# Pair products stored group by group in a DLRM tower: where the stationary operand's neighbours lie in SBUF

## The chip, the cores and the metric

The kernel runs on one core of a Trainium2 chip. The metric is the device time of one execution in microseconds; the time before is the median of three runs. Engines are named as the profile names them: PE (TensorE; PEld is its weight load), DVE (VectorE), ACT (ScalarE), POOL (GpSimd) and SP (SyncE), the last three also issuing DMAs.

## What is computed

A batch of 512 rows looks up 26 embedding fields of 32 floats each. Two cross layers (CIN) without a nonlinearity between them are summed over the 32 embedding positions, joined with 16 dense features, and sent through three dense layers.

```python
e = stack([tbl_f[ids[:, f]] for f in range(26)], axis=1)          # 512 x 26 x 32
x1 = einsum('bik,bjk,hij->bhk', e, e, W1) + b1                    # 128 outputs
x2 = einsum('bik,bjk,hij->bhk', x1, e, W2) + b2
z = concat([x1, x2], axis=1).sum(-1)                              # 512 x 256
h = relu(concat([z, dense_ctx], 1) @ W_top1 + b_top1)             # 272 -> 512
h = relu(h @ W_top2 + b_top2)                                     # 512 -> 256
y = h @ W_top3                                                    # 256 -> 1
```

All operands are float32.

## The kernel before

The batch is cut into four tiles t of 128 rows. The sums over the embedding position are done first: for each row of the batch the kernel forms moments, sums over k of e_i e_i' e_j, and everything after that is linear in them.

**Gathers.** POOL issues one indirect DMA per field and tile (L294), 104 in one unbroken sequence that waits for nothing but the indices. Each tile's 26 gathers count on four semaphores, for the field ranges 0-12, 13-19, 20-23 and 24-25 (PARTS).

**PT and BD.** DVE turns the gathered fields by 32x32 blocks (L375, in `fields`), so that a partition holds (row of a group of four, embedding position) and a column holds a group g of four batch rows; there are NG = 32 groups. `PT` holds, for the two halves of the fields, the 13 fields, a column of ones and the 91 products of two fields of the half (L394 the squares, L396 the runs of n products): NS = 209 columns in all, stored `[P, NS, NG]`, so that one column's 32 groups are neighbours and the columns of one group lie 32 floats apart. `BD` holds the fields again, block-diagonally, for the other operand of the matmul; it is filled by DVE (L382: all of tile 0, then only the last two fields of each tile) and by ACT (L558, `block_diagonal`: the rest).

**Moments.** A unit is four groups of one half. For each group (L685) PE loads 105 or 104 columns of PT as the stationary operand and streams the 104 columns of BD past them; ACT then copies the unit's bank into CA or CB (L573). Tile t has 16 units, over a ring of four PSUM banks. The stationary operand is

```python
lo, m = ((0, MA), (PB, MB))[n // NB]
last = nc.tensor.matmul(bank[u % RING][0:m, i * Q * F:(i + 1) * Q * F],
                        PT[:, lo:lo + m, g], BD[t % 2][:, g, :], start=True, stop=True)
```

A first unit waits for the products of fields 0-12 (`pair_ok`), for the last two fields' part of BD (`bd_last`, after the tile's last gather), for ACT's part (`bd_ok`), and, since it uses the same banks, for the sums of the first dense layer of the tile before (`l1_sum`).

**After the moments.** SP moves parts of CA and CB to other partitions (L273) and gathers others into G4 (L237, L244; for the last tile POOL issues some). PE multiplies with prepared weights: L694 (52 instructions of the trace per tile), L703 (20) and L717 (10). ACT brings z to SBUF (L579, L581). The first dense layer (L728, L731) takes `wt1[:, i, c::C1]` with C1 = 4, every fourth column as one chunk c; DVE adds the dense part and clips (L420, L424). The second layer (L740) takes `wt2[:, i, c::C2]` with C2 = 2, the third is L748. The dense part `hd` is made once at the start (L638, L534, with the bias `bt1`).

**Order.** Each engine's order is written out by hand. On PE: preparation, moments of tile 0, weights that DVE's `add_cross` (L449 to L459) and `inner` (L471 to L496) make ready, the rest of tile 0; then for each further tile the dense layers of the tile before, the moments and the rest. ACT's order per tile is BD of fields 0-19, z of the tile before, BD of fields 20-23, the second layer's output, then the moments' copies. SP's and POOL's DMAs stand in their own queues; POOL's gathers stand ahead of anything else that it issues.

Of the kernel before, what the change touches and what calls it, by code (L numbers as in the profile page):

```python
# [5 lines left out]
def dlrm_cin_tower(nc, x, out):  # L6
# [85 lines left out]
    with ctx:  # L92
        def sb(name, shape, dt=fp32):
            return ctx.enter_context(nc.sbuf_tensor(name, shape, dt))
# [14 lines left out]
        D = late[:, 0:F * ND].rearrange("p (j n) -> p j n", n=ND)  # L109
        PT = sb("PT", [P, NS, NG])  # L110
        BD = [sb(f"BD{i}", [P, NG, Q * F]) for i in range(2)]
# [137 lines left out]
        def _(sp):  # L249
# [9 lines left out]
            sp.dma_start(wt1[:, :, :], x["W_top1"][0:2 * P, :].rearrange("(c p) o -> p c o", p=P)).then_inc(top_in, 16)  # L259
            sp.dma_start(wt2[:, :, :], x["W_top2"].rearrange("(p c) o -> p c o", c=C1)).then_inc(top_in, 16)  # L260
            sp.dma_start(wt3[:, :], x["W_top3"].rearrange("(p c) o -> p (c o)", c=C2)).then_inc(top_in, 16)
# [47 lines left out]
        def _(dve):  # L309
# [6 lines left out]

            nc.vector.memset(PT[:, ONE, :], 1.0)
            for i in range(2):
# [42 lines left out]
            def side(t, lo):  # L361

                half = int(lo >= HF)
                base = half * PB
                return PT[:, base + (EA, EB)[half]:base + (EA, EB)[half] + HF, :], base, half

            def fields(t, p):

                lo, hi = PARTS[p:p + 2]
                e, base, half = side(t, lo)  # L370
                a, b = lo - half * HF, hi - half * HF
                dve.wait_ge(gathered[t][p], 16 * (hi - lo))
                if t and p < 2:
                    dve.wait_ge(c_ps, UNITS * (t - 1) + NB * (half + 1))
                nc.vector.transpose(e[:, a:b, :].rearrange("p f g -> p (f g)"),  # L375
                                    E[:, t, lo:hi, :].rearrange("p f k -> p (f k)")).then_inc(e_ok, 1)

                if t == 0 or hi == F:
                    dve.wait_ge(e_ok, t * NPART + p + 1)
                    for q in range(Q):  # L380
                        rows = slice(q * K, (q + 1) * K)
                        last = nc.vector.tensor_copy(BD[t % 2][rows, :, q * F + lo:q * F + hi],  # L382
                                                     e[rows, a:b, :].rearrange("p f g -> p g f"))
                    if hi == F:
                        last.then_inc(bd_last, 1)

            def products(t, p, end):

                lo, hi = PARTS[p], PARTS[end]
                e, base, half = side(t, lo)  # L390
                a, b = lo - half * HF, hi - half * HF
                dve.wait_ge(e_ok, t * NPART + end)
                sq = base + SQ[half]
                last = nc.vector.tensor_tensor(PT[:, sq + a:sq + b, :], e[:, a:b, :], e[:, a:b, :], ALU.mult)  # L394
                for n in range(max(a, 1), b):
                    last = nc.vector.tensor_tensor(PT[:, base + off(n):base + off(n) + n, :], e[:, 0:n, :],  # L396
                                                   e[:, n:n + 1, :].to_broadcast([P, n, NG]), ALU.mult)
                last.then_inc(pair_ok, 1)
# [112 lines left out]
        def _(act):  # L511
            act.dma_start(wt1d[:, :], x["W_top1"][2 * P:, :]).then_inc(wt1d_in, 16)
            act.dma_start(bt1[:, :], x["b_top1"].rearrange("(p c) -> p c", c=C1)).then_inc(bt1_in, 16)

# [31 lines left out]
            def block_diagonal(t, first=0, end=NPART - 1):  # L546
# [4 lines left out]
                for p in range(first, end):  # L551
# [4 lines left out]
                    for q in range(Q):  # L556
                        rows = slice(q * K, (q + 1) * K)
                        last = nc.scalar.copy(BD[t % 2][rows, :, q * F + c + lo:q * F + c + hi],  # L558
                                              PT[rows, e + lo:e + hi, :].rearrange("p f g -> p g f"))
                if end == NPART - 1:  # L560
# [57 lines left out]
        def _(pe):  # L618
            def fill(plan, first):
                for n, (kind, j) in enumerate(plan, first):  # L620
# [13 lines left out]
                    elif kind == "hd":  # L634
                        if j == 0:
                            pe.wait_ge(prep_sb, 1)
                            pe.wait_ge(wt1d_in, 16)
                        last = nc.tensor.matmul(ps[:, 0:T * P], wt1d[:, j::C1], dT[:, :], start=True, stop=True)  # L638
                    elif kind == "D":
# [28 lines left out]
            def moments(t, first=0, end=UNITS):  # L668
# [5 lines left out]
                for n in range(first, end):  # L674
# [8 lines left out]
                    for i in range(GP):  # L683
                        g = (n % NB) * GP + i
                        last = nc.tensor.matmul(bank[u % RING][0:m, i * Q * F:(i + 1) * Q * F],  # L685
                                                PT[:, lo:lo + m, g], BD[t % 2][:, g, :], start=True, stop=True)
                    last.then_inc(c_ps, 1)
# [35 lines left out]
            def layer1(t):  # L723
# [3 lines left out]
                for c in range(C1):  # L727
                    nc.tensor.matmul(bank[c][:, 0:P], wt1[:, 1, c::C1], z[:, 1, :], start=True, stop=False)  # L728
                pe.wait_ge(z1_ok, t + 1)
                for c in range(C1):  # L730
                    nc.tensor.matmul(bank[c][:, 0:P], wt1[:, 0, c::C1], z[:, 0, :], start=False,  # L731
                                     stop=True).then_inc(l1_ps, 1)
# [72 lines left out]
```

## Time and profile before

| what | value |
|---|---|
| median of 3 runs | 211.63 us (211.52 to 211.83) |
| span of the profiled execution, first to last instruction | 209.1 us |
| the median less that span (lies around the instructions) | 2.5 us |
| PE busy, PE weight load busy | 186.2 us, 176.7 us |
| POOL busy | 113.5 us |
| ACT busy | 109.2 us |
| DVE busy | 91.2 us |

For the profiled execution the page gives its span; no time around it is listed for it alone, so the table sets the median against it. The trace counts a float32 matmul as two instructions with a weight load each: the 256 matmuls of L685 are 512 there.

How to read the rows further down: in the chain of waits a row is start, length, engine, tile, line and how many instructions in a row; the chain is followed back from the last instruction. In the timeline a row is start, length, engine, line, operation, shapes, count and, in brackets, the idle time ahead of it and what ended it. In the groups a row has the sum of busy time and the mean of one in ns. In the table of stretches the columns are the stretch and its length, busy time (instructions) of PE, PEld, DVE, ACT and POOL, then the granted TensorE clock as a share of full speed, the share of the DMA engines and GB/s.

### The profile page before, as it was taken

To read this page: it belongs to the slowest core of one execution; us is meant where nothing else is said; L and a number is where in the kernel's file an instruction comes from. 1 tells how busy PE (TensorE), PEld (TensorE's weight loads), DVE (VectorE), ACT (ScalarE), POOL (GpSimd) and SP (SyncE) were. 2 spreads that over 40 slices of the span, in tenths; PEclk is the share of its full clock that TensorE was granted. 3 is DMA by queue.
4 is the path that set the end of the run, shared out by engine and by line. 5 is a ranking of instruction groups with operands and counts; after the bars stand their busy time and mean duration, and the time that the engine had idled before them with its cause. 6 is when DMAs were issued, how large, how long until landed. Compare 5 with 4: busy or idle time off the path is not lost.

```text
span 209.1 us, 3136 instructions
## 1 busy us (share of the span) xinstructions
PE 186.2 (89%) x1141; PEld 176.7 (84%) x1141; DVE 91.2 (44%) x397; ACT 109.2 (52%) x173; POOL 113.5 (54%) x114
## 2 busy tenths in 40 slices
PE   1998991599999957999999888999997899999995
PEld 0466991599999957999999888999997789999994
DVE  5599956799993356604421064043300730000011
ACT  2347992155666295346566724556691346554011
POOL 4777777799777787777777777776000000101100
PEclk9999999599999996999999997999999999999999
DMA  6860000000221110001211100012010000010100
GB/s 138 299 208 13 17 13 13 14 8 3 42 34 15 39 18 13 14 14 22 43 25 33 29 13 15 13 24 42 11 26 10 0 0 0 14 32 6 35 0 2
DMA packets 9515, 6.85 MB, mean 33 GB/s; under 512 B 4465, under 2 KB 8680, under 8 KB 9372
## 3 DMA queue, kind: packets, MB, share of 16 engines
q1 hardware_dynamic: 5868, 4.81, 8.7%
q0 software_dynamic: 3456, 1.80, 5.2%
q8 instruction: 9, 0.15, 0.3%
q10 hardware_dynamic: 176, 0.03, 0.1%
q14 instruction: 6, 0.05, 0.1%
HBM read 4.93 MB, written 0.00 MB: 24 GB/s over the span
## 4 chain that ended last, share of the span: by engine, by line
PE 64%; POOL 12%; ACT 6%; SPq 6%; issue 5%; DMA 4%; DVE 1%; ACTq 0%
PE bank L685 44%; POOL E L294 12%; PE bank L694 6%; ACT BD L558 4%; PE bank L728 4%; PE bank L731 4%; SPq L273 3%; DMA G<-CB 2%; SPq L244 2%; PE bank L717 2%; PE bank L665 2%; PE bank L740 2%; DMA idx<-in_ids_dram 1%; DMA E<-in_tbl_dram,idx 1%; PE bank L703 1%
## 5 line engine op out<-in xcount | busy, mean ns | idle before, releaser
L294 POOL DMA_INDIRECT E<-in_tbl_dram,idx x104 | 110.5, 1063 | 33.3 <-issue 31.4
L685 PE MATMUL bank<-BD,PT 128*105 128x104 f32 (+1 forms) x512 | 92.9, 346 | 6.8 <-DVE BD L382 6.8
L685 PEld LDWEIGHTS bank<-BD,PT 128*105 128x105 f32 (+1 forms) x512 | 92.3, 273 | 7.5 <-issue 7.5
L573 ACT COPY CA<-bank 105x416 f32<-105x416 f32 x32 | 27.7, 865 | 33.8 <-PE bank L685 33.8
L573 ACT COPY CB<-bank 104x416 f32<-104x416 f32 x32 | 27.8, 869 | 17.9 <-PE bank L685 17.3
L420 DVE TENSOR_TENSOR late<-bank,hd 128x128 f32<-128x128 f32 x16 | 4.7, 291 | 57.5 <-PE bank L731 57.3
L396 DVE TENSOR_TENSOR PT<-PT 128x32 f32<-128x32 f32 (+5 forms) x96 | 28.4, 365 | 0.0
L375 DVE STREAM_TRANSPOSE PT<-E 128x416 f32<-128x416 f32 (+3 forms) x16 | 6.0, 387 | 49.6 <-PE bank L685 34.5
L558 ACT COPY BD<-PT 32x416 f32<-32x416 f32 (+2 forms) x36 | 22.8, 634 | 9.0 <-DVE PT L375 8.6
L237 POOL DMA_DIRECT2D G<-CA x1 | 0.6, 576 | 36.0 <-ACT CA L573 36.0
L537 ACT COPY late<-bank 128x352 f32<-128x352 f32 (+1 forms) x27 | 12.4, 458 | 3.8 <-PE bank L633 2.1
L645 PE MATMUL bank<-SR,w2T 128*128 128x352 f32 x78 | 12.7, 323 | 0.8 <-DVE w2T L356 0.8
L645 PEld LDWEIGHTS bank<-SR,w2T 128*128 128x128 f32 x78 | 12.5, 188 | 0.9 <-ACT W1G L537 0.9
L694 PE MATMUL bank<-CB,VB 91*128 91x128 f32 x104 | 12.4, 276 | 0.0
L694 PE MATMUL bank<-CA,VA 92*128 92x128 f32 x104 | 12.3, 276 | 0.0
L694 PEld LDWEIGHTS bank<-CB,VB 91*128 91x128 f32 x104 | 11.9, 192 | 0.2 <-issue 0.2
L694 PEld LDWEIGHTS bank<-CA,VA 92*128 92x128 f32 x104 | 12.0, 192 | 0.0
L728 PE MATMUL bank<-late,wt 128*128 128x128 f32 x32 | 8.3, 409 | 3.4 <-ACT late L579 3.4
L728 PEld LDWEIGHTS bank<-late,wt 128*128 128x128 f32 x32 | 7.8, 327 | 3.5 <-issue 3.5
L382 DVE COPY BD<-PT 32x64 f32<-32x64 f32 (+3 forms) x28 | 8.1, 289 | 0.5
L740 PE MATMUL bank<-late,wt 128*128 128x128 f32 x64 | 8.3, 283 | 0.0
L731 PE MATMUL bank<-late,wt 128*128 128x128 f32 x32 | 8.2, 408 | 0.0
(69 smaller groups left out, 161.0 us busy)
## 6 DMA issues: line engine op xcount, KB each, us to landing
CA<-in_L_rec_W_dram SPq DMA_DIRECT2D x1, 1664.0 KB, 7.5
E<-in_tbl_dram,idx POOLq DMA_INDIRECT x104, 2.4
wt<-in_W_top_dram SPq DMA_DIRECT2D x2, 512.0 KB, 8.3
G<-CA SPq DMA_DIRECT2D x20, 32.5 KB
w<-in_L_rec_W_dram SPq DMA_DIRECT2D x1, 338.0 KB, 8.5
CA<-CA SPq DMA_DIRECT2D x4, 40.0 KB
G<-CB SPq DMA_DIRECT2D x6, 26.0 KB
CB<-CB SPq DMA_DIRECT2D x4, 37.5 KB
```

What stands on the lines that cost most here:

```text
L294: pool.indirect_dma_start(out=E[:, t, f, :], out_offset=None, in_=x[f"tbl_{f}"][:, :], in_offset=bass.IndirectOffsetOnAxis(ap=idx[:, t, f: ...
L382: last = nc.vector.tensor_copy(BD[t % 2][rows, :, q * F + lo:q * F + hi], e[rows, a:b, :].rearrange("p f g -> p g f"))
L396: last = nc.vector.tensor_tensor(PT[:, base + off(n):base + off(n) + n, :], e[:, 0:n, :], e[:, n:n + 1, :].to_broadcast([P, n, NG]), ALU.mult)
L537: nc.scalar.copy(dst, src).then_inc(prep_sb, 1)
L558: last = nc.scalar.copy(BD[t % 2][rows, :, q * F + c + lo:q * F + c + hi], PT[rows, e + lo:e + hi, :].rearrange("p f g -> p g f"))
L573: nc.scalar.copy(dst, src).then_inc(c_sb, 1)
L645: last = nc.tensor.matmul(ps[:, 0:ND], w2T[a][:, j, :], SR[b][:, :], start=(n_ == 0), stop=(n_ == 2))
L685: last = nc.tensor.matmul(bank[u % RING][0:m, i * Q * F:(i + 1) * Q * F], PT[:, lo:lo + m, g], BD[t % 2][:, g, :], start=True, stop=True)
L694: nc.tensor.matmul(bank[4][:, 0:P], V[h][0:ROWS[h], j, :], (CA, CB)[h][t % 2][0:ROWS[h], (1 - h) * HF + j, :], start=(h == 0 and j == 0), ...
L728: nc.tensor.matmul(bank[c][:, 0:P], wt1[:, 1, c::C1], z[:, 1, :], start=True, stop=False)
L731: nc.tensor.matmul(bank[c][:, 0:P], wt1[:, 0, c::C1], z[:, 0, :], start=False, stop=True).then_inc(l1_ps, 1)
L740: last = nc.tensor.matmul(bank[L2_BANK[c]][:, 0:P], wt2[:, i, c::C2], h1[:, i, :], start=(i == 0), stop=(i == C1 - 1))
```

## The change

`PT` is stored `[P, NG, NS]`, group by group, so that the 104 or 105 weights of one group are neighbouring floats. Everything that reads or writes PT follows: DVE's transposes write each element 209 floats from the last; the products and squares run over 32 groups of n neighbours instead of n columns of 32; ACT's and DVE's copies into BD read runs of neighbours. The first dense layer takes blocks of 128 neighbouring columns (`c * P:(c + 1) * P`) instead of every fourth one; so hidden unit c * 128 + p stands at partition p, and `W_top2` is loaded with its rows in that order (pieces of 1 KB instead of 4 KB), and `b_top1` too (pieces of 4 bytes instead of 16). No instruction is added, removed or moved: each engine issues the same operations in the same order, with other strides.

```diff
-        PT = sb("PT", [P, NS, NG])
+        PT = sb("PT", [P, NG, NS])
...
-            sp.dma_start(wt2[:, :, :], x["W_top2"].rearrange("(p c) o -> p c o", c=C1)).then_inc(top_in, 16)
+            sp.dma_start(wt2[:, :, :], x["W_top2"].rearrange("(c p) o -> p c o", c=C1)).then_inc(top_in, 16)
...
-                nc.vector.transpose(e[:, a:b, :].rearrange("p f g -> p (f g)"),
-                                    E[:, t, lo:hi, :].rearrange("p f k -> p (f k)")).then_inc(e_ok, 1)
+                nc.vector.transpose(e[:, :, a:b].rearrange("p g f -> p f g"), E[:, t, lo:hi, :]).then_inc(e_ok, 1)
...
                         last = nc.vector.tensor_copy(BD[t % 2][rows, :, q * F + lo:q * F + hi],
-                                                     e[rows, a:b, :].rearrange("p f g -> p g f"))
+                                                     e[rows, :, a:b])
...
-                last = nc.vector.tensor_tensor(PT[:, sq + a:sq + b, :], e[:, a:b, :], e[:, a:b, :], ALU.mult)
+                last = nc.vector.tensor_tensor(PT[:, :, sq + a:sq + b], e[:, :, a:b], e[:, :, a:b], ALU.mult)
                 for n in range(max(a, 1), b):
-                    last = nc.vector.tensor_tensor(PT[:, base + off(n):base + off(n) + n, :], e[:, 0:n, :],
-                                                   e[:, n:n + 1, :].to_broadcast([P, n, NG]), ALU.mult)
+                    last = nc.vector.tensor_tensor(PT[:, :, base + off(n):base + off(n) + n], e[:, :, 0:n],
+                                                   e[:, :, n:n + 1].to_broadcast([P, NG, n]), ALU.mult)
...
-            act.dma_start(bt1[:, :], x["b_top1"].rearrange("(p c) -> p c", c=C1)).then_inc(bt1_in, 16)
+            act.dma_start(bt1[:, :], x["b_top1"].rearrange("(c p) -> p c", c=C1),
+                          allow_slow_non_contiguous=True).then_inc(bt1_in, 16)
...
                         last = nc.scalar.copy(BD[t % 2][rows, :, q * F + c + lo:q * F + c + hi],
-                                              PT[rows, e + lo:e + hi, :].rearrange("p f g -> p g f"))
+                                              PT[rows, :, e + lo:e + hi])
...
                         last = nc.tensor.matmul(bank[u % RING][0:m, i * Q * F:(i + 1) * Q * F],
-                                                PT[:, lo:lo + m, g], BD[t % 2][:, g, :], start=True, stop=True)
+                                                PT[:, g, lo:lo + m], BD[t % 2][:, g, :], start=True, stop=True)
...
-                    nc.tensor.matmul(bank[c][:, 0:P], wt1[:, 1, c::C1], z[:, 1, :], start=True, stop=False)
+                    nc.tensor.matmul(bank[c][:, 0:P], wt1[:, 1, c * P:(c + 1) * P], z[:, 1, :], start=True, stop=False)
...
-                    nc.tensor.matmul(bank[c][:, 0:P], wt1[:, 0, c::C1], z[:, 0, :], start=False,
+                    nc.tensor.matmul(bank[c][:, 0:P], wt1[:, 0, c * P:(c + 1) * P], z[:, 0, :], start=False,
```

## Rows read from the trace of the kernel before

**Rows 1.** The page: span, and busy time of each engine.

```profile
span 209.1 us, 3136 instructions
...
PE 186.2 (89%) x1141; PEld 176.7 (84%) x1141; DVE 91.2 (44%) x397; ACT 109.2 (52%) x173; POOL 113.5 (54%) x114
```

**Rows 2.** The chain of waits in order of time: PE's moments and dense layers.

```profile
86.48 1.91 PE bank L740 x16
...
126.71 23.15 PE bank L685 x128
...
168.06 23.13 PE bank L685 x128
191.19 5.83 PE bank L694 x52
...
200.37 1.87 PE bank L728 x8
202.23 1.87 PE bank L731 x8
```

**Rows 3.** The timeline of POOL: gathers 1, 32, 33, 50, 52 and 104 of 104.

```profile
3.35 1.17 POOL L294 DMA_INDIRECT E<-in_tbl_dram,idx  x1 [1.88 <-DMA idx<-in_ids_dram]
...
43.26 5.26 POOL L294 DMA_INDIRECT E<-in_tbl_dram,idx  x1 [0.30 <-issue]
48.82 4.30 POOL L294 DMA_INDIRECT E<-in_tbl_dram,idx  x1 [0.30 <-issue]
...
74.16 2.52 POOL L294 DMA_INDIRECT E<-in_tbl_dram,idx  x1 [0.30 <-issue]
...
78.23 0.94 POOL L294 DMA_INDIRECT E<-in_tbl_dram,idx  x1 [0.30 <-issue]
...
144.31 0.94 POOL L294 DMA_INDIRECT E<-in_tbl_dram,idx  x1 [0.31 <-issue]
```

**Rows 4.** The timeline of DVE: the first products and last gather of tile 1.

```profile
72.36 3.50 DVE L396 TENSOR_TENSOR PT<-PT 128x32 f32<-128x32 f32 x12
...
80.56 0.24 DVE L375 STREAM_TRANSPOSE PT<-E 128x64 f32<-128x64 f32 x1 [0.69 <-DMA E<-in_tbl_dram,idx]
80.84 0.86 DVE L382 COPY BD<-PT 32x64 f32<-32x64 f32 x4
```

**Rows 5.** The table of stretches: the granted clock around the moments.

```profile
39.20:42.70 3.50, 3.50 (x20) 3.50 (x20) 3.50 (x12) 1.20 (x2) 2.78 (x3) 0.50 0.10 16
...
160.60:168.00 7.40, 6.25 (x38) 5.66 (x37) 4.62 (x20) 2.64 (x7) 0.00 (x0) 1.00 0.00 0
```

**Rows 6.** The waits: who waited for whom, us in total, times, longest.

```profile
PE bank L685 <- DVE BD L382: 6.8, 1, 6.8
```

**Rows 7.** The timeline of ACT: a copy of moments and the copy behind it.

```profile
171.15 0.85 ACT L573 COPY CA<-bank 105x416 f32<-105x416 f32 x1 [0.52 <-PE bank L685]
171.81 0.29 ACT L593 COPY late<-bank 1x128 f32<-1x128 f32 x1
```

**Rows 8.** Groups: all runs of products on DVE (the page), and one form of them.

```profile
L396 DVE TENSOR_TENSOR PT<-PT 128x32 f32<-128x32 f32 (+5 forms) x96 | 28.4, 365 | 0.0
...
L396 DVE TENSOR_TENSOR PT<-PT 128x160 f32<-128x160 f32 x8 | 2.5, 315 | 0.0
```

**Rows 9.** The timeline of DVE: the last two operations of the cross sums.

```profile
51.63 0.44 DVE L458 TENSOR_TENSOR late<-late 128x156 f32<-128x156 f32 x1
51.97 0.33 DVE L459 TENSOR_TENSOR late<-late 128x156 f32<-128x156 f32 x1
```

**Rows 10.** The timeline after the last moments: SP's moves.

```profile
192.13 3.24 SPq L273 DMA_DIRECT2D CB<-CB  x4
```

**Rows 11.** The bias loads (issuer, KB, us to landing), and the bias's first reader.

```profile
bt<-in_b_top_dram ACTq DMA_DIRECT2D x1, 2.0 KB, 2.1
...
bt<-in_b_top_dram SPq DMA_DIRECT2D x1, 1.0 KB, 9.2
...
7.80 0.69 ACT L534 ACTIVATE hd<-bank,bt 128x512 f32<-128x512 f32 x1 [2.18 <-PE bank L638]
```

More of the change, by code:

```diff
@@ L315, in link @@
                 dve.wait_ge(chain, links[0])
-            nc.vector.memset(PT[:, ONE, :], 1.0)
+            nc.vector.memset(PT[:, :, ONE], 1.0)
             for i in range(2):
@@ L364, in side @@
                 base = half * PB
-                return PT[:, base + (EA, EB)[half]:base + (EA, EB)[half] + HF, :], base, half
+                return PT[:, :, base + (EA, EB)[half]:base + (EA, EB)[half] + HF], base, half
             def fields(t, p):
@@ L637, in fill @@
                             pe.wait_ge(wt1d_in, 16)
-                        last = nc.tensor.matmul(ps[:, 0:T * P], wt1d[:, j::C1], dT[:, :], start=True, stop=True)
+                        last = nc.tensor.matmul(ps[:, 0:T * P], wt1d[:, j * P:(j + 1) * P], dT[:, :], start=True, stop=True)
                     elif kind == "D":
```

## Prediction

> **What bounds the kernel now.** I read the busy times first: PE works in 89% of the span, its weight load in 84%, no other engine in much over half [rows 1]. A busy PE says little about why it is busy, so the chain of waits came next: nearly half of it is L685, the moments, in pieces such as 23.13 us for 128 instructions [rows 2]. That is 181 ns for one instruction with 104 moving columns. The same chain has L694, whose weights are 128 neighbouring floats, at 5.83 / 52 = 112 ns with 128 moving columns: fewer columns to stream take longer here. Three more rows tell why. L740 takes every second column as a weight and needs 1.91 / 16 = 119 ns; L728 and L731 take every fourth one and need 1.87 / 8 = 234 ns [rows 2], with the same 128 moving columns and 128 weights. Only the distance between the weights differs: 4 and 8 bytes run at the streaming pace, 16 bytes double the time. L685's weights are 128 bytes apart; 181 / 104.5 = 1.73 ns per weight is near the 234 / 128 = 1.83 of L728. So PE waits for its weight load in L685, L728 and L731.
>
> The second stream is POOL's. Its gathers run without a pause from 3.35 to 145.25 us [rows 3], whatever the other engines do; tile 3 cannot start before the last one. In the kernel before this hides: its moments start at 168.06 [rows 2].
>
> **The change, part by part.**
>
> *Moments on PE.* With neighbouring weights an instruction should take L694's pace for fewer columns: 112 x 104/128 = 91 ns if all of it scales, 112 if nothing does. I take 92, since the moving columns are what is left. A tile's 128 instructions then need 11.8 us (11.7 to 14.4) instead of 23.1. ACT must keep up: a unit is eight instructions, 0.74 us, and ACT's copy of it shows as 0.85, but the next copy began 0.66 us after it did [rows 7]. So ACT can take a unit per 0.66 to 0.87 us, 10.6 to 13.9 us per tile; I leave PE as the limit, and the upper end goes into the range.
>
> *Clock.* At the start of tile 0's moments the granted clock was 0.50, that is 1.2 GHz, after PE had sat idle for 6.8 us [rows 6]; there 20 instructions took 3.5 us, 175 ns each [rows 5]: the slow weights cost nothing extra at the low clock, so neighbouring ones gain nothing there. Ahead of tile 3's moments the clock was 1.00 with PE busy for 6.25 of 7.4 us [rows 5]. In the new kernel PE waits for gathers between tiles, about 3 of 9 us by the sum below. I count one stretch of 3.5 us at half clock in tile 3: 20 instructions instead of 38, so 3.5 - 20 x 0.092 = 1.7 us. The ends are 0 and 1.7. The Trainium skill, "TensorE: Matmul & The Clock Gate", section "HAM oscillation", says that pauses between bursts send the clock back to half; by it a PE that outruns its data pays this in each tile, and the sum holds one such payment, without it the time would be 1.7 us lower. The trace agrees for tile 0 [rows 5]; no run here shows the other tiles with a PE that waits.
>
> *Where it goes in tiles 0 to 2.* Tile 1's last gather is issued at 78.23, tile 3's at 144.31 [rows 3]: 66.08 us for two tiles, 33.0 each. PE's round was 168.06 - 126.71 = 41.35 us [rows 2], 23.15 of it moments; it becomes about 11.8 + 1.7 + 18.2 less 1.7 for the dense layer, 30.0 us. So from tile 1 on PE waits for gathers, by some 3 us a tile, and all that PE gains earlier than that is lost in the wait: tile 0 gives nothing to the end, tile 1 starts only as early as its gathers allow (transpose at 80.56 [rows 4]). What counts is the last gather.
>
> *From the last gather to the last moments.* Tile 1's last gather ended its issue at 79.17 and DVE began on it at 80.56, 1.39 us later [rows 3, 4]; the transpose and four copies ended at 81.70, and PE needs some 0.15 us more, as at tile 0's start. So tile 3: 145.25 + 1.39 + 1.14 + 0.15 = 147.9. The dense layers of tile 2 end about a microsecond before, and ACT's BD copies (fewer than before in time, since their reads become neighbouring) before that.
>
> *DVE.* The transposes write with hops, and the products work in runs of 1 to 12. The nearest row is L459's second pass, runs of 12 on all operands: 156 elements in 0.33 us [rows 9], against 315 ns for 160 in one of L396's groups [rows 8], so some 8% more; the upper end is L458's 0.44 [rows 9], whose one operand hops at every element, 40% more. On the path lie only one transpose of 64 elements and four small copies, 1.1 us together: plus 0.1 (0 to 0.4). The other products are covered by the wait for gathers; if the cover goes, they cost the 8% of 28 us over four tiles, 2 us.
>
> *First dense layer.* L728's eight instructions at 117 instead of 234 ns save 0.93 us at the end; L731's save 0 to 0.93, because DVE's sums and clips, eight operations, come next and then set the pace. I take 0.4: 1.3 together. L638 lies in the preparation, ahead of the 6.8 us in which PE waits for gathers [rows 6]: nothing.
>
> *Loads.* The bias in 4-byte pieces landed within 2.1 us in larger ones; the worst small load on record is 9.2 us [rows 11]. It is first read at 7.80; a landing at 10.4 would delay the preparation by 2.6 us, inside the same 6.8 us. W_top2 is first read by L740 at 86.48 [rows 2], when all loads are long in: nothing. The index load starts before the bias and could be held up by it by tenths, which would move every gather; 0 to 0.4.
>
> *Sum, against the span.* Tile 3's moments begin at 148.0 and take 11.8 + 1.7, to 161.5. From there to the end of the span was 209.1 - 191.19 = 17.9 us, less 1.3 makes 16.6: 178.1. SP's moves follow ACT's last copy at the same distance as before [rows 10], as long as PE sets the pace. With the 2.5 us by which the median of the runs stands above the span: **180.6 us**.
>
> **Rivals.**
>
> *A. The gathers come later.* Two gathers took 5.26 and 4.30 us instead of 0.94, both during DVE's cross sums, and one 2.52 during a run of products: it began at 74.16, while L396 ran from 72.36 to 75.86 [rows 3, 4]. A DVE busy with two-operand work holds POOL off. Longer products would do so more often. Each such wait costs 1.6 to 4.3 us at the end, one to two of them 4 to 8: 184.6 to 188.6. Against: 104 gathers at the 1.25 us of an undisturbed one (0.94 and 0.30 of issue) are 130 of the 141.9 us from 3.35 to 145.25, and the three waits named are 9.3 of the other 12, so all other products together cost 3. The Trainium skill, "Vector Engine (DVE) Microarchitecture Reference", section "Measured stream behaviour on trn2", states 1.05 ns per element for pair-aligned runs, 1.30 for pairs that start on an odd word and 1.71 where the destination hops at each element; with 209 floats per group half the runs start odd, which speaks for this rival. The trace's 0.33 and 0.44 us lie between the first and the last of these figures [rows 9]. By the page the products might be a quarter longer and the forecast itself unchanged, since they are off the path. Chance 0.13.
>
> *B. PE or ACT keeps a slower pace* than 92 ns: at 14.4 us a tile, the time is 183.2. For it speaks ACT's 0.85 us; against it [rows 7]. Chance 0.08.
>
> *C. The gathers come sooner*, since the two long waits fall differently: one less is 3.4 us, 177.2. Chance 0.04.
>
> *D. Slower.* POOL is held off by nearly all products. The new time is the end of the last gather plus 35.4 us; it passes 211.6 when that end passes 176.2, 31 us later than now. L396 is 28 us in all [rows 8] and would be up to 40% longer, so 39 us of blocking would give 220 (180.6 + 39). It needs nearly every run to block in full, which the runs before did not. Chance 0.02.
>
> *E. The distance of the weights is not what costs*, and L685 stays at 181 ns: then little but ACT's shorter copies remains, 210 to 212. Three pairs of rows speak against it [rows 2]. Chance 0.03.
>
> **How the numbers follow.** Forecast 0.70, A 0.13, B 0.08, C 0.04, D 0.02, E 0.03. Low end: no clock loss and one long wait less, 180.6 - 1.7 - 3.4 = 175.5. High end: B's 2.6 with one more wait of 4.3, 187.5. Outside lie D, E, part of A and what I have not thought of. About 0.2% is what a measurement of this kernel can tell from no change. Faster: all but D and E, with a third of E, 0.96; same 0.01; slower 0.03.
>
> **What would show it.** L685's instructions near 92 ns at full clock in the chain, L728's near 117; the last gather's issue still ending near 145; tile 3's moments starting 3 us after it; a chain that is POOL's gathers for two thirds of the span; a granted clock of 0.50 for some 3 us at the start of moments. Wrong would be: gathers that end much later, L685 at 112 ns or more, ACT back to back in the moments, or PE, not the gather, deciding the start of tile 3.

## The result, and the profile after

The new kernel takes 184.93 us (median of 4 runs, 182.61 to 185.66) against 211.66 us (median of 4, 211.52 to 211.83): a ratio of 0.870, with a 95% interval of 0.864 to 0.875. The forecast was 180.6, the range 175.5 to 187.5; the time lies inside it, 4.3 us above the forecast. The profiled execution took 184.78 us, 1.78 of them outside its span. The new kernel's runs lie further apart than those of before; where too few comparable runs of a kernel remain, no interval is given below.

The page after, its span, busy times, granted clock in 40 slices and the shares of the chain:

```profile
span 183.0 us, 3136 instructions
...
PE 143.8 (79%) x1141; PEld 132.7 (73%) x1141; DVE 92.6 (51%) x397; ACT 94.6 (52%) x173; POOL 119.4 (65%) x114
...
PEclk9999999958999999566999999999999558999999
...
POOL 60%; issue 17%; PE 16%; DMA 3%; ACT 2%; DVE 1%; ACTq 0%
```

Against [rows 1] PE is busy for 42.4 us less and its weight load for 44.0 less, while the span falls by 26.1. POOL's busy time has grown by 5.9 us, with the same 104 gathers, and the chain is now POOL's for 60% plus the 17% of issue between its gathers.

The chain of waits after, in order of time, from tile 2's dense layers on (start, length, engine, tile, line, count):

```profile
147.50 2.08 PE bank L728 x8
...
154.02 0.64 PE bank L748 x4
154.66 11.96 PE bank L685 x128
166.62 5.83 PE bank L694 x52
...
175.88 0.89 PE bank L728 x8
176.78 0.89 PE bank L731 x8
```

L685 needs 11.96 / 128 = 93.4 ns where it needed 181 [rows 2]; L728 and L731 at the end need 0.89 / 8 = 111 ns where they needed 234; L694, whose weights were neighbours before, stays at 5.83. The chain has two things in it that the forecast did not have: L728 at 2.08 us for eight, more than before the change, and dense layers that end only where the moments begin. PE came to that L728 after a wait for ACT, as its timeline has it:

```profile
147.50 2.08 PE L728 MATMUL bank<-late,wt 128*128 128x128 f32 x8 [3.50 <-ACT late L579]
```

The timeline of POOL after, the gathers that took over 2 us, and the last one:

```profile
42.92 5.76 POOL L294 DMA_INDIRECT E<-in_tbl_dram,idx  x1 [0.30 <-issue]
48.98 4.31 POOL L294 DMA_INDIRECT E<-in_tbl_dram,idx  x1 [0.30 <-issue]
...
56.36 2.07 POOL L294 DMA_INDIRECT E<-in_tbl_dram,idx  x1 [0.30 <-issue]
...
61.23 2.99 POOL L294 DMA_INDIRECT E<-in_tbl_dram,idx  x1 [0.31 <-issue]
...
101.40 3.13 POOL L294 DMA_INDIRECT E<-in_tbl_dram,idx  x1 [0.31 <-issue]
...
136.51 3.14 POOL L294 DMA_INDIRECT E<-in_tbl_dram,idx  x1 [0.30 <-issue]
...
150.06 0.95 POOL L294 DMA_INDIRECT E<-in_tbl_dram,idx  x1 [0.30 <-issue]
```

Six gathers are held for so long, where before it was three [rows 3]. The 104 durations add up to 116.21 us, before to 110.33: 5.9 more, and the last gather's issue ends at 151.01 instead of 145.25, 5.8 later.

What DVE does at those times (its timeline after):

```profile
47.41 0.44 DVE L458 TENSOR_TENSOR late<-late 128x156 f32<-128x156 f32 x1
47.88 0.18 DVE L457 TENSOR_TENSOR late<-late 128x13 f32<-128x13 f32 x1
...
52.14 0.32 DVE L458 TENSOR_TENSOR late<-late 128x156 f32<-128x156 f32 x1
52.38 0.15 DVE L470 TENSOR_TENSOR CB<-late 128x1 f32<-128x1 f32 x1
...
56.29 1.15 DVE L482 TENSOR_TENSOR CA<-late,CB 128x11 f32<-128x11 f32 x11
...
62.22 1.14 DVE L482 TENSOR_TENSOR CA<-late,CB 128x11 f32<-128x11 f32 x11
...
75.37 3.58 DVE L395 TENSOR_TENSOR PT<-PT 128x32 f32<-128x32 f32 x12
...
100.20 3.53 DVE L395 TENSOR_TENSOR PT<-PT 128x32 f32<-128x32 f32 x12
...
135.31 3.53 DVE L395 TENSOR_TENSOR PT<-PT 128x32 f32<-128x32 f32 x12
```

Inside a run each operation starts a little before the end of the one ahead; at 47.88 one does not (47.41 + 0.44 = 47.85), because there DVE waits for its own result. The gather held since 42.92 ends 0.8 us later, at 48.68. The two of 3.1 us end at 104.53 and 139.65, each 0.8 us after a run of products has ended (103.73, 138.84). The one held since 48.98 ends at 53.29, 0.8 us after the last long cross sum (52.46); there DVE goes on without a pause, but with sums of 1 to 16 elements. So a gather that is held goes on when DVE pauses or turns to short operations. All six that were held met operations with both inputs in SBUF. DVE's L356, 4.00 us from 15.41 on in the kernel before, takes one input from PSUM; the gathers that began at 16.10 and 17.35 took 0.94 us each, and in none of the traces is one held there. The runs of products are no longer than before (3.53 against 3.50 [rows 4]); the gathers that are held now began 1.20 us into the runs of tiles 2 and 3. In tile 1's run of 75.37, as long, none is held.

Not all of the delay comes from these runs. Gather 40 of 104 begins at 64.53 instead of 61.34, 3.2 us late, after two gathers were held around the sums L482 of tile 0; 1.8 us of this is won back by the end of tile 1's gathers, among which the kernel before had held one [rows 3]. DVE's work in tile 0 stands where it stood, to within 0.2 us, and even the place of the gather in it is the same: 0.07 us into L482 after, where it was held for 2.07 us, and 0.06 us into the same sums (L483) before, where it passed:

```profile
56.13 1.18 DVE L483 TENSOR_TENSOR CA<-late,CB 128x11 f32<-128x11 f32 x11
56.19 0.96 POOL L294 DMA_INDIRECT E<-in_tbl_dram,idx  x1 [0.30 <-issue]
```

That in tiles 2 and 3 the two meet at the same place may have its reason in the waits (us in total, times, longest). DVE's transposes before:

```profile
DVE PT L375 <- PE bank L685: 34.5, 4, 10.7
DVE PT L375 <- DMA E<-in_tbl_dram,idx: 15.0, 6, 7.0
```

and after:

```profile
DVE PT L375 <- DMA E<-in_tbl_dram,idx: 53.9, 13, 12.6
```

Before, they mostly waited for PE; now for gathers alone, so a run of products would start at a set place in POOL's sequence. This is argued, not shown. In `il4` (below), where the transposes wait for PE as before (37.8 us in all), two gathers are held as well, 3.12 us each, from 1.20 and 1.19 us into the runs of tiles 2 and 3 on.

The granted clock, in the table of stretches after (columns as in [rows 5]):

```profile
39.20:42.70 3.50, 3.50 (x20) 3.50 (x21) 3.50 (x12) 1.26 (x2) 2.80 (x3) 0.50 0.10 16
147.00:151.00 4.00, 3.50 (x16) 3.50 (x17) 0.82 (x4) 0.69 (x3) 3.09 (x4) 0.50 0.11 12
154.66:166.60 11.94, 11.94 (x130) 11.94 (x131) 1.68 (x5) 10.93 (x16) 0.58 (x1) 1.00 0.06 12
```

Tile 0's moments start at 1.2 GHz with 20 instructions in 3.5 us, as before. The stretch of half clock that the forecast put into tile 3's moments lies ahead of them, in tile 2's dense layers, which PE began after a wait of 3.5 us; the moments themselves run at 2.4 GHz throughout.

### The profile page after: what moved, and what is told of

It reads as the page before. It is cut to its first block, busy times and chain, and to the rows that moved or that the text cites. A ratio compares the mean times of both kernels' runs of the same rounds, so it can differ in the third digit from the quotient of the medians.

```text
span 183.0 us, 3136 instructions
## 1 busy us (share of the span) xinstructions
PE 143.8 (79%) x1141; PEld 132.7 (73%) x1141; DVE 92.6 (51%) x397; ACT 94.6 (52%) x173; POOL 119.4 (65%) x114
## 4 chain that ended last, share of the span: by engine, by line
POOL 60%; issue 17%; PE 16%; DMA 3%; ACT 2%; DVE 1%; ACTq 0%
POOL E L294 60%; PE bank L685 7%; PE bank L694 3%; PE bank L728 2%; ACT BD L558 2%; DMA E<-in_tbl_dram,idx 1%; PE bank L703 1%; DMA idx<-in_ids_dram 1%; PE bank L731 1%; PE bank L740 1%; PE bank L748 1%; PE bank L717 1%; DVE PT L375 0%; ACT late L588 0%; DVE late L419 0%
## 5 line engine op out<-in xcount | busy, mean ns | idle before, releaser
L294 POOL DMA_INDIRECT E<-in_tbl_dram,idx x104 | 116.3, 1118 | 33.2 <-issue 31.4
L685 PE MATMUL bank<-BD,PT 128*105 128x104 f32 (+1 forms) x512 | 51.6, 265 | 10.8 <-DVE BD L381 6.9
L685 PEld LDWEIGHTS bank<-BD,PT 128*105 128x105 f32 (+1 forms) x512 | 50.8, 181 | 11.8 <-issue 11.8
L375 DVE STREAM_TRANSPOSE PT<-E 128x416 f32<-128x416 f32 (+3 forms) x16 | 8.6, 538 | 53.9 <-DMA E<-in_tbl_dram,idx 53.9
L573 ACT COPY CA<-bank 105x416 f32<-105x416 f32 x32 | 24.9, 903 | 18.1 <-PE bank L685 18.1
L558 ACT COPY BD<-PT 32x416 f32<-32x416 f32 (+2 forms) x36 | 15.3, 426 | 34.6 <-DVE PT L375 34.2
L395 DVE TENSOR_TENSOR PT<-PT 128x32 f32<-128x32 f32 (+5 forms) x96 | 28.6, 369 | 0.0
L573 ACT COPY CB<-bank 104x416 f32<-104x416 f32 x32 | 24.3, 911 | 0.0
L728 PE MATMUL bank<-late,wt 128*128 128x128 f32 x32 | 6.3, 360 | 11.8 <-ACT late L579 11.8
L728 PEld LDWEIGHTS bank<-late,wt 128*128 128x128 f32 x32 | 5.5, 259 | 12.4 <-issue 7.8
L694 PE MATMUL bank<-CA,VA 92*128 92x128 f32 x104 | 12.4, 276 | 0.4 <-ACT VB L543 0.4
L694 PE MATMUL bank<-CB,VB 91*128 91x128 f32 x104 | 12.4, 276 | 0.0
L694 PEld LDWEIGHTS bank<-CA,VA 92*128 92x128 f32 x104 | 11.9, 192 | 0.5 <-issue 0.5
L694 PEld LDWEIGHTS bank<-CB,VB 91*128 91x128 f32 x104 | 11.9, 192 | 0.2 <-issue 0.2
L740 PE MATMUL bank<-late,wt 128*128 128x128 f32 x64 | 9.0, 297 | 0.1
L740 PEld LDWEIGHTS bank<-late,wt 128*128 128x128 f32 x64 | 8.6, 213 | 0.5 <-issue 0.5
L717 PE MATMUL bank<-G,W1G 104*128 104x128 f32 (+1 forms) x40 | 6.2, 312 | 1.9 <-DMA G<-CB 1.9
```

The source lines that it names most:

```text
L294: pool.indirect_dma_start(out=E[:, t, f, :], out_offset=None, in_=x[f"tbl_{f}"][:, :], in_offset=bass.IndirectOffsetOnAxis(ap=idx[:, t, f: ...
L375: nc.vector.transpose(e[:, :, a:b].rearrange("p g f -> p f g"), E[:, t, lo:hi, :]).then_inc(e_ok, 1)
L395: last = nc.vector.tensor_tensor(PT[:, :, base + off(n):base + off(n) + n], e[:, :, 0:n], e[:, :, n:n + 1].to_broadcast([P, NG, n]), ALU.mult)
L573: nc.scalar.copy(dst, src).then_inc(c_sb, 1)
L694: nc.tensor.matmul(bank[4][:, 0:P], V[h][0:ROWS[h], j, :], (CA, CB)[h][t % 2][0:ROWS[h], (1 - h) * HF + j, :], start=(h == 0 and j == 0), ...
L717: last = nc.tensor.matmul(bank[5][:, 0:P], W1G[0:k, s, :], G4[t % 2][0:k, s, :], start=(s == 0), stop=(s == JG - 1))
```

## The experiments

Line numbers of the experiments differ by a few from those of the two kernels, where lines were added. Ratios are to the kernel before, run on the same chip.

### Each half of the change alone

`l1_only` has the first dense layer in blocks of columns, with W_top2 and b_top1 to match, and PT as before; `pt_only` is the other half.

```diff
...
-                    nc.tensor.matmul(bank[c][:, 0:P], wt1[:, 1, c::C1], z[:, 1, :], start=True, stop=False)
+                    nc.tensor.matmul(bank[c][:, 0:P], wt1[:, 1, c * P:(c + 1) * P], z[:, 1, :], start=True, stop=False)
...
```

> The kernel before with the first dense layer's blocks of columns alone; PT stays as it was. Theory (16 bytes between weights doubles the load): L728 and L731 fall from 234 to about 117 ns an instruction, and since PE still sets the pace in tiles 1 to 3, about 1.5 us go in tile 1, 1.9 each in tiles 2 and 3 and 1.3 at the end: 205 us. Rival (the distance is not the cause): 211.6 us, 234 ns.

> The change with PT group by group, the first dense layer as before. Theory (the gathers set the start of tile 3): the dense layers are mostly hidden in the wait for gathers, so 1.3 us come back at the end and 0 to 1.5 ahead of tile 3: 186 to 188 us. Rival (the dense layers' side chain sets the start of tile 3): 188 to 191 us.

`l1_only` took 205.74 us, ratio 0.972 (0.967 to 0.977). Its chain:

```profile
80.39 2.04 PE bank L729 x8
...
165.23 23.13 PE bank L686 x128
...
197.54 0.89 PE bank L729 x8
```

The moments stay at 181 ns, so these 5.6 us come from the dense layer alone: 16 instructions of 111 instead of 234 ns are 2.0 us a tile, 5.9 for three. Tile 0 adds little, since PE starts that layer there at half clock, with 255 ns an instruction. `pt_only` took 185.41 us (182.35 to 186.66, no interval), a little less than was expected; its tail has L728 and L731 at 1.87 us each. So the same half that is worth 5.6 us while PE sets the pace is worth about half a microsecond, within the spread, once gathers do. The parts do not add up, since what bounds them differs.

### How far apart may weights lie?

Two kernels store two, or four, groups side by side, so that the weights of one group lie 8, or 16, bytes apart. The amount of work is the same.

```diff
-        PT = sb("PT", [P, NG, NS])
+        IL = 2
+        PT = sb("PT", [P, NG // IL, NS, IL])
...
-                                                PT[:, g, lo:lo + m], BD[t % 2][:, g, :], start=True, stop=True)
+                                                PT[:, g // IL, lo:lo + m, g % IL], BD[t % 2][:, g, :], start=True, stop=True)
...
```

> The change with two groups interleaved, PT as [P, NG/2, NS, 2]: weights lie 8 bytes apart. Theory (what counts is whether two weights share 16 bytes): L685 at about 93 ns as with neighbours; the transposes write pairs and may be shorter; 182 to 186 us. Rival (any distance costs): L685 between 100 and 180 ns, 190 to 205 us.

> The change with four groups interleaved, PT as [P, NG/4, NS, 4]: weights lie 16 bytes apart. Theory: L685 is back at 180 to 195 ns an instruction, and the time at 205 to 214 us. Rival (the cost grows with the distance, 128 bytes being the dear one): L685 below 150 ns, 185 to 200 us.

With 8 bytes 183.64 us (180.92 to 187.85), ratio 0.864 (0.855 to 0.872); with 16 bytes 212.39, ratio 1.006 (1.004 to 1.008). Tile 3's moments in the chains of the two, first 8 bytes:

```profile
152.88 12.70 PE bank L686 x128
```

and 16 bytes:

```profile
169.31 24.77 PE bank L686 x128
```

That is 99 ns (at full clock, with ACT's copies back to back, so that PE alone may need less), where 93 were expected, and 193.5 ns. The doubling sets in between 8 and 16 bytes; 128 bytes, at 181 ns, are no worse. The Trainium skill, "Advanced Engine Details and Errata", section "SBUF Cachelines", speaks of 16-byte lines and of at least two hits on a line for full speed. Floats 4, 8 and 16 bytes apart hit a line four times, twice and once: the three numbers agree with it.

### What do the gathers cost each kernel?

In two kernels POOL gathers for tile 0 only, and tiles 1 to 3 use tile 0's fields again: three quarters of the gathers are left out, and the outputs of tiles 1 to 3 are those of tile 0's fields.

```diff
-                for p, (lo, hi) in enumerate(zip(PARTS, PARTS[1:])):
+                for p, (lo, hi) in enumerate(zip(PARTS, PARTS[1:])) if t == 0 else ():
...
-                dve.wait_ge(gathered[t][p], 16 * (hi - lo))
+                dve.wait_ge(gathered[0][p], 16 * (hi - lo))
...
-                nc.vector.transpose(e[:, :, a:b].rearrange("p g f -> p f g"), E[:, t, lo:hi, :]).then_inc(e_ok, 1)
+                nc.vector.transpose(e[:, :, a:b].rearrange("p g f -> p f g"), E[:, 0, lo:hi, :]).then_inc(e_ok, 1)
```

> The kernel before with the gathers of tile 0 alone; tiles 1 to 3 use tile 0's fields, so the gathers of three tiles are left out. Theory (PE's weight load bounds it, the gathers only hold tile 1): 206 to 210 us. Rival (gathers matter before too): under 200.

> The changed kernel with the gathers of tile 0 alone; tiles 1 to 3 use tile 0's fields. Theory (the gathers hide a third of what the change is worth on PE): 160 to 168 us, so that the change is worth 42 to 48 us here against 26.7 with all gathers. Rival (ACT's copies or the dense layers are the new bound): 175 us or more.

On the kernel before: 210.58 us (ratio 0.997, 0.994 to 0.999), 0.6 above what was expected. On the new one: 166.45 us (162.63 to 166.78, no interval). Without the later gathers the change is worth 210.58 - 166.45 = 44.1 us by the medians, 47.9 by the fastest of the four runs; with them 26.7. So 17 us of what PE gains, or some more, is taken back by waiting for gathers, which the kernel before had hidden. This counts the whole of the later gathers; what their holding costs is the next question.

### Pauses in DVE's runs

If a gather is held until DVE pauses, pauses give POOL its pace back. `link` lets DVE wait for its own last instruction; it takes no work away. It is added after the longer products (n from 3 on), each pair of cross sums from n = 3 on, and each of L482's operations, in the new kernel and in the one before.

```diff
                     last = nc.vector.tensor_tensor(PT[:, :, base + off(n):base + off(n) + n], e[:, :, 0:n],
                                                    e[:, :, n:n + 1].to_broadcast([P, NG, n]), ALU.mult)
+                    if 3 <= n < b - 1:
+                        link(last)
...
                         last = nc.vector.tensor_tensor(b, b, xb, ALU.add)
+                        if 3 <= n < HF - 1:
+                            link(last)
...
```

> The change, and DVE waits for its own operation after each product with n from 3 on, after each pair of cross sums from n = 3 on, and after each of the inner sums of the L482 row. Theory (POOL cannot get past a run of DVE's two-operand operations that has no pause): no gather takes over 1.5 us, the last one's issue ends at 135 to 140 instead of 151, and the time is 166 to 174 us. Rival (the long gathers are DMA's or POOL's own): the last gather still ends near 150 and the time is 184 to 187, DVE's extra waits on top.

> The same pauses on DVE in the kernel before. Theory: the last gather's issue ends at 133 to 138 instead of 145, and the time moves little, 209 to 212 us, because PE's slow weight loads set the pace of tiles 2 and 3 there; only the start of tile 1 can gain, up to 2 us. Rival (the gathers bound the kernel before too): 200 us or less.

In the new kernel 173.06 us (171.75 to 174.4), ratio 0.815 (0.810 to 0.819): 11.9 us faster than without pauses. POOL's timeline there, its longest gather and its last:

```profile
65.55 1.90 POOL L294 DMA_INDIRECT E<-in_tbl_dram,idx  x1 [0.30 <-issue]
...
136.68 0.95 POOL L294 DMA_INDIRECT E<-in_tbl_dram,idx  x1 [0.30 <-issue]
```

The longest is above the 1.5 us that were expected as the most. The last one ends at 137.63, 13.4 us earlier, and POOL's share of the chain falls from 60% to 14%. In the kernel before the same pauses bring it to 136.44 (8.8 earlier), and the time to 210.78, ratio 0.998 (0.995 to 1.001): no difference. Its moments are as they were, in its chain:

```profile
168.81 23.14 PE bank L689 x128
```

So DVE does hold the gathers in both kernels, and only the new one waits for them. What it is in DVE's work that POOL waits for is not shown.

### ACT's order

In the new kernel ACT copies tile 3's BD ahead of z of tile 2, and PE waits for z in its dense layers. `z_first` turns the two round; `gaps_z` does so with the pauses.

```diff
-                block_diagonal(t, 0, 2)
                 z_out(t - 1)
-                block_diagonal(t, 2)
+                block_diagonal(t)
```

> The change, and ACT brings z of the tile before to SBUF before it copies the next tile's fields into BD, so that the dense layers no longer stand behind a gather. Theory (the last gather sets the start of tile 3 and the dense layers come in about 1 us behind it): 183 to 185 us, at most 1.5 us better. Rival (the dense layers behind ACT's copies are what made tile 3 late): 179 to 181 us.

> The change with DVE's pauses and with z first. Theory: with the gathers ending near 137, PE's round is as long as the gathers', so both are needed: 164 to 172 us, some 1 to 3 us better than the pauses alone. Rival (the gathers do not move): 182 to 185 us.

`z_first`: 184.4 us (180.22 to 187.32, no interval), no difference that this spread lets one see. `gaps_z` was expected to be the faster of the two with pauses, and missed: 179.38 us, ratio 0.850 (0.847 to 0.853), 6.3 us slower than pauses alone. The chain between the dense layers of tile 1 and the moments of tile 2 in it:

```profile
109.22 1.40 PE bank L720 x10
110.90 0.55 ACT BD L562
...
115.83 0.32 ACT BD L562
116.17 0.38 ACT late L592
...
117.23 0.93 PE bank L688 x8
```

and with pauses alone:

```profile
108.71 0.32 ACT BD L562
...
111.09 0.93 PE bank L689 x8
```

ACT now stands at z of tile 1, which hangs on the last moves into G4 (L720 waits for them), while the fields of tile 2 lie ready; all twelve of its copies into BD, 5.25 us, come after that wait and lie on the path, where `after_gaps` has only the last four there. Most of the loss is older: in tile 1 the same twelve copies end at 82.17 and the moments begin at 82.37 instead of 79.94, at a granted clock of 0.50 where it was 1.00, and tile 1's third unit begins at 88.39 instead of 83.38, 5.0 us late. Tile 2's moments are 6.1 us late, tile 3's 5.4 (148.83 against 143.48). The order of the kernel had filled ACT's wait.

### Fewer pauses, and PE kept busy

Pauses cost DVE time. `gaps_few` keeps only those at n = 5, 8 and 10 of the products, n = 4, 6 and 8 to 11 of the cross sums, n = 1, 5 and 9 of L482. `gaps_few_warm` adds matmuls whose result nobody reads (8, 6 and 5 per place), where PE waits in tiles 0 to 2, so that its clock stays up.

```diff
+            def keep(t, n):
+                for _ in range(n if t < T - 1 else 0):
+                    nc.tensor.matmul(bank[6][:, P:2 * P], ident[:, :], ident[:, :], start=True, stop=True)
...
```

> The change with fewer pauses on DVE: three per run of products (after n = 5, 8 and 10), twelve in the cross sums, three in each half of the inner sums. Theory: one pause about every microsecond is enough for a gather to pass, so the last gather's issue ends at 137 to 142; the inner sums end sooner than with all pauses, so that tile 0 loses less; 170 to 173.5 us. Rival (a gather needs a pause of its own each time, and fewer pauses bring the long gathers back): the last gather ends after 144 and the time is 176 or more.

> The same with matmuls on constants, whose results nobody reads, put where PE waits: 8 ahead of tile 0's inner weights, 6 and 5 ahead of the two DMA waits of tiles 1 and 2. Theory (with the gathers out of the way, half clock in the dense layers of tiles 0 and 2 costs 2 to 4 us): the granted clock there is 1.00 and the time 166 to 170. Rival (the clock falls all the same, or the added matmuls cost what they save): 171 to 174 us.

`gaps_few`: 171.32 us (170.95 to 172.05), ratio 0.812 (0.808 to 0.816), 13.6 us under the new kernel; no other version is faster beyond its spread. No gather takes over 1.3 us, the 104 durations add up to 102.07, and the last ends at 136.90. PE's timeline:

```profile
133.57 2.08 PE L734 MATMUL bank<-late,wt 128*128 128x128 f32 x8 [2.20 <-ACT late L585]
```

The dense layers of tile 2 still begin after a wait of PE, at half clock. The chain is POOL's for 57% again, up to a gather at 127.23; from there it runs through ACT's copies, z and these dense layers, not through the last gather. `gaps_few_warm`: 171.04 us, ratio 0.811 (0.806 to 0.817), no difference from `gaps_few`; the expectation of 166 to 170 missed. The clock rows of `gaps_few` and of this one, and PE's timeline in it:

```profile
PEclk9999999985899999699999999999997559999999
PEclk9999999975999999999999999999999969999999
```

```profile
134.37 1.24 PE L742 MATMUL bank<-late,wt 128*128 128x128 f32 x8 [2.63 <-ACT late L585]
135.40 1.92 PE L745 MATMUL bank<-late,wt 128*128 128x128 f32 x8
...
140.70 1.54 PE L691 MATMUL bank<-BD,PT 128*105 128x104 f32 x14
```

The matmuls kept the clock up in tile 0 behind the start of its moments, where POOL hides any gain. In tile 2 they lie ahead of another wait of 2.63 us: L742 has a granted clock of 0.96, L745 of 0.50 again, and tile 3 starts at 140.70, against 140.85 in `gaps_few`. What the half clock there costs was thus not separated.

## Why the prediction was off

The time lies in the range because its upper end allowed 2.6 us for rival B and 4.3 us for one more long wait. That the median came within 4.3 us of the forecast is in part luck: the way to it was rival A's, and three smaller terms took back 2.5 us. The forecast and the profiled execution, step by step:

| step | forecast | profiled | difference |
|---|---|---|---|
| end of the last gather's issue | 145.25 | 151.01 | +5.76 |
| from there to tile 3's moments | 2.75 | 3.65 | +0.90 |
| tile 3's moments, clock loss with them | 13.5 | 11.96 | -1.54 |
| from their end to the end of the span | 16.6 | 16.38 | -0.22 |
| outside the span | 2.5 | 1.78 | -0.72 |
| sum | 180.6 | 184.78 | +4.18 |

**The step that failed** is "the last gather's issue still ending near 145". The forecast took POOL's sequence over unchanged from the trace of before, as running "whatever the other engines do", although [rows 3] already show it held; it ended 5.8 us later, and 184.78 lies in rival A's range of 184.6 to 188.6, which had been given 0.13. Rival A named the right cause, a DVE busy with two-operand work, but expected it from longer products. These did not get longer: all runs of L395 are 28.6 us, 369 ns on average, against 28.4 and 365 [rows 8]. That is 1% more, and not the quarter more that rival A reckoned with. (Its remark that 0.33 and 0.44 us lie between the rates that it quotes, 1.05 to 1.71 ns per element, does not come out of the rows: for 156 elements they are 2.1 and 2.8 ns each. Nothing in the sum hangs on it.)

What did change is how often a gather is held, not how long the work is that holds it: 3.2 us arose in tile 0's sums, 1.8 were won back by the end of tile 1's gathers, and 4.4 came in the products of tiles 2 and 3. Even the end of the last gather in one trace was no fixed number to take over. In three kernels in which PE sets the pace it is 145.25 (before), 147.61 (`l1_only`) and 149.90 (`il4`), which PE hides there; in those that wait for it, without pauses, it is 148.72 (`il2`), 149.83 (`pt_only`), 150.65 (`z_first`) and 151.01. The forecast's argument against A, that all other products of before had cost only 3 us, was read from the lowest of these. The runs with pauses show the holding, and that it decides the time: the last gather ends 13.4 us earlier, the new kernel is 11.9 us faster and the one before is not.

**The mechanism was right.** Weights 4 bytes apart run at the streaming pace: 93.4 ns against 92 forecast. The new bound is the gathers, and PE's gain in tiles 0 to 2 is lost in waiting, as the forecast had it. The 2.5 us outside the span set a median against the span of another execution; in single executions it is 1.8. L728 and L731 need 111 ns against 117, and the tail came to 0.2 us of its term. The loads cost nothing that shows. Rival B's price did not come, but the sign that the prediction had named for it did, "ACT back to back in the moments": from 155.67 on ACT has no idle time there, and its copies of the second half go at PE's pace, 0.75 us a unit. Which of the two would be faster alone is not shown:

```profile
161.53 6.00 ACT L573 COPY CB<-bank 104x416 f32<-104x416 f32 x8
```

**Two terms were off in opposite directions.** The forecast let tile 2's dense layers end "about a microsecond before" tile 3's data; they ended about 0.9 us after it (DVE's last copy into BD ends at 153.64 and PE needs 0.15; L685 began at 154.66). The chain comes to them not from the last gather but from the one that began at 142.47, through ACT's copies and z of tile 2. And it put 1.7 us of half clock into tile 3's moments, where there was none. The clock fell one piece of work earlier, in those dense layers, whose L728 needed 2.08 us instead of 0.89. The clock row above shows 5 or 6 in tile 0's moments, from tile 0's dense layers (begun after a wait of 7.67 us) to the start of tile 1's moments, and in tile 2's dense layers (3.50 us), and none in tile 1's, which PE began after a wait of 0.59 us. The prediction's reading of the Trainium skill, that a PE that outruns its data pays in each tile, thus holds ahead of tiles 1 and 3 and not ahead of tile 2.

**DVE and ACT, sized wrongly with little effect.** Groups by form, after:

```profile
L375 DVE STREAM_TRANSPOSE PT<-E 128x416 f32<-128x416 f32 x4 | 3.6, 910 | 25.4 <-DMA E<-in_tbl_dram,idx 25.4
...
L558 ACT COPY BD<-PT 32x416 f32<-32x416 f32 x12 | 6.7, 560 | 3.5 <-DVE PT L375 3.4
```

The transposes with hopping writes went from 609 to 910 ns, 49% more, outside the 0 to 40% given; the products cost 1% more instead of 8. ACT's copies into BD, which the forecast only called shorter, went from 919 to 560 ns. On the chain above tile 3's moments lie two transposes and eight of ACT's copies: the transposes take 563 instead of 411 and 393 instead of 306 ns, the copies 402 instead of 572 and 317 instead of 410 ns each, together some 0.8 us less than before.

**Still open.** Why a gather passes some runs of two-operand work and not others: in tile 1's run two gathers began 0.41 and 1.66 us into it and took 0.94 and 1.03 us, in tiles 2 and 3 one that began 1.20 us into it was held to the end; in the kernel before one that began 1.80 us into tile 1's run was held and one 1.82 us into tile 3's was not, and L482 above held one or let it pass at the same place. Why the runs of the new kernel spread: they also spread without the later gathers (162.63 to 166.78). It may be the holding, which differs from kernel to kernel, but there is one trace for each. And what the half clock of tile 2's dense layers costs.

## What to carry to other kernels

Before a large gain on the bounding engine is counted, follow the stream that bounds next, and ask what the change does to the times at which its neighbours run: here the next stream's pace depended on another engine's work, and taking its end over from one old trace, in which nothing waited for it, cost 5.8 us. Look at the distance of a stationary operand's neighbours as one looks at its size: for float32 here, 4 or 8 bytes cost nothing or little, 16 and 128 double the instruction, or nearly. Where indirect gathers on POOL bound a kernel, a long run of two-operand work on DVE wants a pause every microsecond or so; here such pauses, which remove no work at all, took off another 13.6 us.

## What the runs showed of the hardware that was not expected

- The distance of the weights has a step, not a slope: 93.4 ns at 4 bytes, 99 at 8, 193.5 at 16, 181 at 128.
- POOL's indirect gathers can stand still for as long as DVE works on two operands in SBUF without a pause, 5.76 us in one case, and go on some 0.8 us after it pauses or turns to operations of a few elements; in `gaps_few`, with fewer and well-spaced pauses, none took over 1.3 us, in `after_gaps` one took 1.90. The Trainium skill, "SBUF — State Buffer", section "Who interferes with whom", has a DVE instruction with two SBUF inputs contend with GpSimd's reads of SBUF, and reports a probe in which such work did not stall DMA. The holding fits the first; against the second, such work here held the issue of POOL's indirect gathers, and the measurement decides.
- A transpose whose writes hop by 209 floats costs 910 ns instead of 609; with pairs of neighbours (`il2`) it costs 611, so two neighbours are enough for DVE too:

```profile
L376 DVE STREAM_TRANSPOSE PT<-E 128x416 f32<-128x416 f32 x4 | 2.4, 611 | 24.3 <-DMA E<-in_tbl_dram,idx 24.2
```
